# Vector engine normalises the layer-norm tiles, and the attention bias and exp are done in halves

### Which function is being tuned?

```python
def _layernorm(x, axis=-1, eps=1e-5):
    m = jnp.mean(x, axis=axis, keepdims=True)
    v = jnp.var(x, axis=axis, keepdims=True)
    return (x - m) / jnp.sqrt(v + eps)

# second attention: 16 query heads of 64, one shared key/value head, a null key, causal
sim = jnp.einsum('bhid,bjd->bhij', q, k)
rel = dynamic_pos_bias(n, ...)                # [heads, n, n], depends on i - j only
sim = sim + attn_bias[None]                   # null bias and rel
sim = jnp.where(causal_mask[None, None], max_neg, sim)
attn = jax.nn.softmax(sim, axis=-1)
out = jnp.einsum('bhij,bjd->bhid', attn, v)
```

### Which lines change?

In the layer norm, `stC` becomes one DVE instruction, (x - mean) * rstd; the small product -mean * rstd on DVE and the 1024-wide ACT instruction go. In the heads, a step that has both 512-column halves does its bias addition and its Exp once per half. The first score matmul of the next step waits for the first half's addition alone, and each matmul with V for its own half's Exp. The buffer of the bias window is still given back by the second half's addition (`vbias = vh[1]`).

```diff
         def stC(lt):
             pa = lt % 2
             P.wait("vector", "S", bm[lt])
-            vbm[lt] = P.do("vector", lambda e, pa=pa: e.scalar_tensor_tensor(
-                lnscr[:, 4 * pa + 1:4 * pa + 2], lnscr[:, 4 * pa:4 * pa + 1],
-                -1.0, lnscr[:, 4 * pa + 3:4 * pa + 4],
-                op0=Alu.mult, op1=Alu.mult), inc="V")
-            P.wait("scalar", "V", vbm[lt])
-            cm_[lt] = P.do("scalar", lambda e, lt=lt, pa=pa: e.activation(
-                xn_tok[:, pa, :], stream[:, lt, :], AF.Identity,
-                bias=lnscr[:, 4 * pa + 1:4 * pa + 2],
-                scale=lnscr[:, 4 * pa + 3:4 * pa + 4]), inc="S")
+            cm_[lt] = P.do("vector", lambda e, lt=lt, pa=pa: e.tensor_scalar(
+                xn_tok[:, pa, :], stream[:, lt, :], lnscr[:, 4 * pa:
+                                                          4 * pa + 1],
+                lnscr[:, 4 * pa + 3:4 * pa + 4],
+                op0=Alu.subtract, op1=Alu.mult), inc="V")
...
                 def emit_av(m, ti=ti, h=h, qh=qh):
                     qc0m = max(0, m // 4 - 2 * qh)
                     par = m % 2
-                    P.wait("tensor", "S", exp_d[(ti, m)])
                     if m == 0 and ti > 0:
                         P.wait("tensor", "V", rb_done_t[ti - 1])
                     lastm = 0
                     for l in range(qc0m, 2):
+                        P.wait("tensor", "S", exp_d[(ti, m)][l])
...
-                    else:
-                        P.wait("tensor", "V", stt_prev)
                     for l in range(qc0l, 2):
                         if mt == 0 and ti > 0:
                             P.wait("tensor", "V", rbq[(ti - 1, l)])
+                        if mt > 0:
+                            P.wait("tensor", "V",
+                                   stt_h[(ti, mt - 1)].get(l, stt_prev))
...
-                    swrev = bass.AP(arC, SWBASE + s * 2048 + par * 1024
-                                    + w - 1, [[10240, 128], [-1, w]])
-                    vbias = P.do("vector", lambda e, qc0l=qc0l, w=w,
-                                 swrev=swrev, bbuf=bbuf:
-                                 e.scalar_tensor_tensor(
-                        bbuf[:, soff + qc0l * 512:soff + 1024],
-                        psA[:, soff + qc0l * 512:soff + 1024],
-                        -CSTAB, swrev, op0=Alu.add, op1=Alu.add), inc="V")
+                    sw0_ = SWBASE + s * 2048 + par * 1024 + w - 1
+                    vh = {}
+                    for l in range(qc0l, 2):
+                        wseg = 512
+                        swrev = bass.AP(arC, sw0_ - (l - qc0l) * 512,
+                                        [[10240, 128], [-1, wseg]])
+                        vh[l] = P.do("vector", lambda e, l=l, swrev=swrev,
+                                     bbuf=bbuf: e.scalar_tensor_tensor(
+                            bbuf[:, soff + l * 512:soff + l * 512 + 512],
+                            psA[:, soff + l * 512:soff + l * 512 + 512],
+                            -CSTAB, swrev, op0=Alu.add, op1=Alu.add),
+                            inc="V")
+                    vbias = vh[1]
                     swm_p[(ti, mt)] = vbias
+                    stt_h[(ti, mt)] = vh
                     stt_prev = vbias
...
-                    P.wait("scalar", "V", vbias)
                     if (ti, mt - 2) in et_free:
                         P.wait("scalar", "T", et_free[(ti, mt - 2)])
+                    eh = {}
+                    for l in range(qc0l, 2):
+                        P.wait("scalar", "V", vh[l])
+                        eh[l] = P.do("scalar", lambda e, l=l, par=par,
+                                     bbuf=bbuf: e.activation(
+                            etv2(s, par, l * 512, l * 512 + 512),
+                            bbuf[:, soff + l * 512:soff + l * 512 + 512],
+                            AF.Exp), inc="S")
                     exp_pp = exp_prev
-                    exp_prev = P.do("scalar", lambda e, qc0l=qc0l, par=par,
-                                    bbuf=bbuf: e.activation(
-                        etv2(s, par, qc0l * 512, 1024),
-                        bbuf[:, soff + qc0l * 512:soff + 1024], AF.Exp),
-                        inc="S")
-                    exp_d[(ti, mt)] = exp_prev
+                    exp_prev = eh[1]
+                    exp_d[(ti, mt)] = eh
```

More of the change, by code:

```diff
@@ L344, in ln_tiles_pipe, with stA @@
             lts = list(range(NLT))
-        am, bm, cm_, dm, vbm = {}, {}, {}, {}, {}
-        def stA(lt, prev2=None):
+        am, bm, cm_, dm = {}, {}, {}, {}
+        def stA(lt):
             pa = lt % 2
@@ L354, in stA @@
             P.wait("vector", "V", v1)
-            if prev2 is not None:
-                P.wait("vector", "S", cm_[prev2])
             am[lt] = P.do("vector", lambda e, pa=pa: e.bn_aggr(
@@ L365, in stB @@
             if prev2 is not None:
-                P.wait("scalar", "V", vbm[prev2])
+                P.wait("scalar", "V", cm_[prev2])
             s0 = P.do("scalar", lambda e, pa=pa: e.activation(
@@ L379, in stC @@
             P.wait("vector", "S", bm[lt])
-            vbm[lt] = P.do("vector", lambda e, pa=pa: e.scalar_tensor_tensor(
-                lnscr[:, 4 * pa + 1:4 * pa + 2], lnscr[:, 4 * pa:4 * pa + 1],
-                -1.0, lnscr[:, 4 * pa + 3:4 * pa + 4],
-                op0=Alu.mult, op1=Alu.mult), inc="V")
-            P.wait("scalar", "V", vbm[lt])
-            cm_[lt] = P.do("scalar", lambda e, lt=lt, pa=pa: e.activation(
-                xn_tok[:, pa, :], stream[:, lt, :], AF.Identity,
-                bias=lnscr[:, 4 * pa + 1:4 * pa + 2],
-                scale=lnscr[:, 4 * pa + 3:4 * pa + 4]), inc="S")
+            cm_[lt] = P.do("vector", lambda e, lt=lt, pa=pa: e.tensor_scalar(
[3 more added lines that the diff above has]
+                op0=Alu.subtract, op1=Alu.mult), inc="V")
         def stD(lt):
             base = 2048 + (lt % 2) * 1024
-            P.wait("tensor", "S", cm_[lt])
+            P.wait("tensor", "V", cm_[lt])
             for j in range(8):
@@ L413, in ln_tiles_pipe @@
             if i + 1 < len(lts):
-                stA(lts[i + 1], lts[i - 1] if i >= 1 else None)
+                stA(lts[i + 1])
                 stB(lts[i + 1], lts[i - 1] if i >= 1 else None)
@@ L1225, in hstream @@
             swm_p = {}
+            stt_h = {}
             sw_marks = {}
@@ L1375, in hstream @@
                         P.wait("vector", "T", trb0)
-                        P.wait("vector", "S", exp_d[(ti, mt - 2)])
+                        P.wait("vector", "S", exp_d[(ti, mt - 2)][1])
                         if s == 1 and odd_dma:
```

### Where does the old version spend its time?

How to read it: one execution, slowest core, us unless ns; L and a number is a source line. 1 busy time by engine, 2 the same in 40 slices (tenths; PEclk the granted TensorE clock), 3 DMA queues, 4 the chain that set the end, 5 groups by cost and what they waited for, 6 DMA issues and landing times.

```text
span 4425.1 us, 33620 instructions; the slowest of 8 cores (4368.2 to 4425.1 us)
## 1 busy us (share of the span) xinstructions
PE 3022.4 (68%) x10103; PEld 1001.5 (23%) x10242; DVE 1300.7 (29%) x2182; ACT 1442.2 (33%) x1802; POOL 459.8 (10%) x801
## 2 busy tenths in 40 slices
PE   3456887278872689899465556666666662699888
PEld 1123221032221233334220111111111121234333
DVE  3433002120035311211423334443444375311211
ACT  2430895008952201201203333343433333211210
POOL 0000000000000011011001111111111130011011
PEclk8668555685555899889665555555555575799899
DMA  4002004940000234234238799879988700234343
GB/s 99 3 3 31 21 0 48 109 61 11 0 10 20 86 114 138 91 114 129 27 28 69 61 72 71 75 66 74 75 72 71 79 1 20 86 133 136 114 143 130
DMA packets 85845, 297.84 MB, mean 67 GB/s; under 512 B 15138, under 2 KB 15282, under 8 KB 84904
## 3 DMA queue, kind: packets, MB, share of 16 engines
q0 software_dynamic: 78288, 276.67, 42.1%
q1 hardware_dynamic: 7384, 19.01, 1.2%
HBM read 313.51 MB, written 29.49 MB: 78 GB/s over the span
## 4 chain that ended last, share of the span: by engine, by line
PE 47%; DMA 18%; ACT 13%; DVE 11%; issue 7%; another core or an unknown queue 3%; DVEq 1%; POOL 0%; ACTq 0%; SPq 0%; POOLq 0%
DMA arC<-tbl 16%; PE psA L1041 13%; ACT arC L816 6%; PE psA L1093 6%; PE psB L1093 6%; PE psA L805 4%; PE psB L759 4%; DVE arD L1328 2%; PE psA L1165 2%; ACT xn_tok L385 2%; PE psB L394 1%; PE psB L805 1%; ACT arA L1050 1%; PE psB L1290 1%
## 5 line engine op out<-in xcount | busy, mean ns | idle before, releaser
L1041 PE MATMUL psA<-xnT,arC 128*128 128x512 bf16 x2256 | 587.1, 423 | 5.0 <-issue 2.9
L1310 PE MATMUL psA<-arA,arB 64*128 64x512 bf16 x640 | 328.4, 604 | 237.0 <-DVE arA L1328 135.3
L1050 ACT ACTIVATE arA<-psA,b1T_s 128x512 bf16<-128x512 f32 x256 | 175.8, 687 | 897.4 <-PE psA L1041 897.3
L1290 PE MATMUL psB<-arC,arB 128*65 128x512 bf16 x640 | 345.1, 621 | 126.2 <-ACT arC L1343 125.1
L816 ACT ACTIVATE arC<-psA,cm 128x2048 bf16<-128x2048 f32 x128 | 251.6, 1966 | 296.3 <-PE psB L805 281.2
L1059 DVE TENSOR_TENSOR arA<-arA,psB 128x512 bf16<-128x512 bf16 x256 | 176.0, 688 | 492.2 <-ACT arA L1050 492.2
L1041 PEld LDWEIGHTS psA<-xnT,arC 128*128 128x128 bf16 x2304 | 240.5, 107 | 337.3 <-issue 150.2
L1093 PE MATMUL psA<-arB,arA 128*128 128x512 bf16 x1136 | 300.3, 386 | 12.2 <-ACT arA L1050 9.4
L1248 POOL DMA_DIRECT2D arC<-tbl x384 | 206.7, 539 | 914.1 <-DVE arA L1328 458.1
L1093 PE MATMUL psB<-arB,arA 128*128 128x512 bf16 x1120 | 298.1, 386 | 1.4
L1328 DVE SCALAR_TENSOR_TENSOR arD<-psA,arC 128x1024 f32<-128x1024 f32 (+1 forms) x192 | 200.8, 1046 | 301.1 <-DMA arC<-tbl 165.8
(11 more groups left out here) (249 smaller groups left out, 2770.6 us busy)
## 6 DMA issues: line engine op xcount, KB each, us to landing
arC<-w_b POOLq DMA_DIRECT2D x128, 512.0 KB, 5.2
arB<-w_b POOLq DMA_DIRECT2D x128, 512.0 KB, 5.6
arC<-tbl POOLq DMA_DIRECT2D x256, 256.0 KB, 10.3
w_b<-W_t POOLq DMA_DIRECT2D x2, 8192.0 KB, 130.6
arC<-tbl POOLq DMA_DIRECT2D x128, 128.0 KB, 8.4
stream<-x SPq DMA_DIRECT2D x16, 512.0 KB, 23.1
arC<-ws_b POOLq DMA_DIRECT2D x16, 512.0 KB, 5.2
arB<-ws_b POOLq DMA_DIRECT2D x16, 512.0 KB, 5.0
```

Of the source, the lines that this page charges most:

```text
L1041: e.matmul(psA[:, ts(m, 512)], w1sl(buf, m, k), xnT[:, k, ts(lc, 512)], start=(k == 0), stop=(k == 7)), inc="T")
L1050: e.activation(hid[:, e_i, m, :], psA[:, ts(m, 512)], AF.Gelu, bias=bias[0][:, bias[1]: bias[1] + 1], scale=1.0), inc="S")
L1290: e.matmul(psB[0:65, soff + l * 512:soff + l * 512 + 512], vtok[:, m, :], etv2(s, par, l * 512, l * 512 + 512), start=(m == 0), stop=False ...
L1310: e.matmul(psA[:, soff + l * 512:soff + l * 512 + 512], ksrc[base:base + 64, ts(mt)], qT[base:base + 64, h // 2, qh * 1024 + l * 512:qh * ...
```

### How long did it take before?

| what | value |
|---|---|
| time, median of 3 runs | 4474.59 us (4436.04 to 4617.43) |
| profiled execution: time | 4426.61 us |
| profiled execution: span of its slowest core | 4425.1 us |
| busy PE / DVE / ACT / POOL | 68% / 29% / 33% / 10% |
| in the stretch 2500 to 3000 us (heads of the second attention) | PE 313.22, DVE 199.32, ACT 191.64 us busy of 500; PE clock granted 0.50; DMA engines 0.85 busy, 71 GB/s |
| in the stretch 3000 to 3500 us | PE 323.15, DVE 202.73, ACT 196.07 us busy of 500; PE clock granted 0.50; DMA engines 0.90 busy, 74 GB/s |
| chain that ended last: largest part | DMA arC<-tbl, 16% of the span |

### What did the forecast say?

Bias-window fetches were taken to bound the heads, DVE in series the layer norm. Longer loop +10, waits -15 to -30, layer norm -13 to +31, stated sum -18 to +26 us, near nothing: 4445 us, range 4395 to 4495.

### Faster or slower?

New time over old: 0.9953, so close to no change.

| what | before | with the change |
|---|---|---|
| time, median of 41 runs each | 4427.48 us (4389.41 to 4627.41) | 4395.07 us (4376.13 to 4607.64) |
| ratio to before | | 0.9953 (95% interval 0.9937 to 0.9968), about -21 us |

The kernel is faster by half a per cent, well inside 2%.

The account below looks back on a forecast made before the run.

Parts of the forecast that it names:

- a sum of -18 to +26 us: Whole kernel: longer fetch loop, waits given back in the heads and layer norm taken together, called near nothing.
- +10 for the longer loop: Heads: two half additions take 0.15 us more per fetch loop, over 64 loops +10 us, part perhaps hidden.
- -30 for the waits: Heads: a fifth of the additions' waits on PE, on both output buffers, given back by the split, -15 to -30 us.
- -13 for the layer norm: Layer norm: lower end of -13 to +31 us for 64 tiles, at 3.15 to 3.85 us per tile against 3.36.
- the bias-window fetch sets the pace of the heads: Heads: a stream's loop is 10.24 us of DMA and 1.24 us of DVE, covering two steps of that stream.
- The strongest way to the other side: Heads: window fetches overlap better, each of 256 full-width steps loses 0.69 us, -177 us, 4270 us; faster by over 2% 0.07.
- DVE would do the layer norm all in series: Layer norm: about 2.5 us of DVE work per tile plus the new instruction's 0.65 to 1.35 us, 3.15 to 3.85 us.

### Why was the prediction right, and by how much it was off?

The prediction was that nearly nothing would change, by a sum of -18 to +26 us, and that the time would be 4445 us, with a range from 4395 to 4495 us. The measured ratio is 0.9953 (0.9937 to 0.9968), or -21 us, and the median 4395.07 us. The mechanism and the class, within 2%, were right. That the median lies inside the range is luck: it is 0.07 us above its lower end. The sum itself was added up wrongly at its lower end: +10 for the longer loop, -30 for the waits and -13 for the layer norm give -33 us, not -18 (which takes only -15 for the waits). The measured -21 us lies outside the sum as stated and inside the one added up rightly.

**Main cause.** The change is worth so little because the heads go at the pace of the window fetch, and what the split takes from the additions' waits for PE comes back as waits for the fetch: with the split alone, 121 us less and 120 us more in the mean of the 8 cores. What gain there is comes, as far as is shown, from the layer norm, where a 1.24 us instruction on ACT became one of 0.81 us on DVE and the transposes and the copy left the loop. With the layer-norm part alone the kernel had a ratio of 0.9961 (0.9929 to 0.9992), about -17 us, of which the traces account for 11.5: a tile goes every 3.16 us instead of 3.36. With the head part alone it had 0.9975 (0.9943 to 1.0006), about -11 us, an interval that holds 1. In its trace the heads, against those in the trace of the kernel before, were 4 us shorter on cores 4 to 7 and 11 us longer on cores 0 to 3. So a gain of the head part with full fetches is not shown.

**That the bias-window fetch sets the pace of the heads: right, and strongly.** With the fetches cut to 64 columns, and every instruction on the engines kept, the kernel took 0.9282 (0.9218 to 0.9346) of the time, a window landed after about 3 us instead of 10 us, and the heads took 885.9 us instead of 1192.2 (mean of the 8 cores). This is why a change of the addition and of Exp, which rearranges 256 full-width steps, is worth so little.

**That the split makes the fetch loop longer, by 0.15 us and 10 us in all: mis-sized.** It was worked out from the durations of single instructions, 2 x 0.689 - 1.224 us. The two halves follow each other with no wait between them and overlap: the pair takes 1.29 us. From the landing of a window to the next fetch it is 1.98 us after and 1.92 before. The term is 0.06 x 64 = 4 us, an estimate from these rows.

**That the split gives back 15 to 30 us where the additions wait for PE: not contradicted in size, wrong in kind.** It was taken as a fifth of those waits. In fact some 65% of them went. With the full change 97 of 120 us came back as waits for the fetch (mean of cores 4 to 7), with the split alone nearly all of it (120 of 121 us, mean of the 8 cores). With short fetches, where the stage repeats within 0.5 us, the whole split gained 12.6 us; the split of the addition alone 2.6 us and that of Exp alone 6.2 us. There PE runs without a gap through the full-width steps, 1.96 us each, and what gets shorter is mostly the start of each of 16 pairs of tasks, from 4.17 to 3.50 us. How much of that survives under the full fetch stays open: the times (-11 us, interval -25 to +3 us) allow nothing as well as all of it.

**The strongest way to the other side, 0.69 us saved in each of 256 steps, 4270 us: rightly held unlikely.** Even with the fetch out of the way nothing of the kind appeared, since PE then has no idle time within the full-width steps.

**That DVE would do the layer norm all in series, 3.15 to 3.85 us per tile: the lower end came true.** The new instruction was bounded by 0.65 and 1.35 us and the rest put at 2.5 us; they are 0.81 and 2.35 us, together 3.16 us. The account of the limit was off: DVE idles 0.21 to 0.26 us per tile, waiting for rstd, so the loop runs through ACT's Ln and Exp, not through DVE's own work alone. The Trainium skill, page "VectorE: DVE Perf Modes", section "The perf-mode tier table", gives an fp32 `tensor_scalar` from SBUF the 2x mode and an fp32 `tensor_tensor` only the 1x mode. The trace agrees in the direction: 1024 columns take 0.81 us here, against 1.22 us for the bias addition of 1024 columns, which has a second tensor (it is a `scalar_tensor_tensor` and reads PSUM, a case that the table does not list).

**The absolute time.** More than half of the distance between 4445 and 4395 us is no effect of the change. The forecast lies between the median of three runs (4474.59 us) and the profiled execution (4426.61 us), and the kernel before had a median of 4427.48 us when it was timed 41 times. By the ratio, some 21 us are the gain itself.

### What carries over to other kernels?

When an engine's idle time is shortened in a stage whose chain runs through a transfer, look for the wait to come back under the transfer's name: the two numbers to compare are the idle that ended on the engine and the idle that ended on the DMA, before and after. Price a split by the duration of the pair, not by twice the half, and ask whether the engine that is to profit has any gap in the steady state; here only the starts of tasks had one. To find how much a small rearrangement is worth under a noisy, transfer-bound stage, take the transfer away first: the heads then repeated within 0.5 us, and parts of 3 and 6 us could be told apart.

### What did the runs show of the hardware?

Two additions of 512 columns with no wait between them take 1.29 us together (0.685 us is the mean of one, so they overlap by 0.08 us). Two Exps of 512 columns take 1.15 us behind a whole addition (0.63 us is the duration of one, so they overlap by 0.11 us), and 1.23 us behind two half additions: there the second Exp has to wait for the second half. The first row is of the kernel with Exp alone split and short fetches, the second of the kernel with both split and short fetches, core 5:

```profile
2618.34 1.15 ACT L1348 ACTIVATE arC<-arD 128x512 bf16<-128x512 f32 x2 [0.41 <-DVE arD L1329]
```

```profile
2609.89 1.27 DVE L1333 SCALAR_TENSOR_TENSOR arD<-psA,arC 128x512 f32<-128x512 f32 x2
...
2610.65 1.23 ACT L1352 ACTIVATE arC<-arD 128x512 bf16<-128x512 f32 x2
```

The two additions end at 2611.16 us, and the second Exp, which ends at 2611.88 us and lasts 0.63 us, starts at about 2611.25 us. The Trainium skill, page "ScalarE: Activation LUTs", section "What ACT_TABLE_LOAD costs", puts the overlap of back-to-back ACTIVATEs at about 93 ns. The first row agrees, within the rounding.

A window of 256 KB landed after 10.1 us and one of 16 KB, into the same 128 partitions, after 3.2 us (core 7; 9.6 and 2.7 us on core 5); the share of time in which the DMA engines were busy fell from 0.87 to 0.17 (core 7, 2300 to 3100 us):

```profile
core 7: us, PE busy (x) PEld busy (x) DVE busy (x) ACT busy (x) POOL busy (x), PEclk, DMA share, GB/s
2300.00:3100.00 800.00, 510.13 (x986) 87.21 (x986) 322.36 (x346) 311.84 (x368) 140.76 (x263) 0.50 0.87 72
```

and with short fetches:

```profile
2300.00:3100.00 800.00, 657.59 (x1304) 113.80 (x1303) 422.77 (x453) 410.17 (x483) 184.06 (x344) 0.50 0.17 10
```

The granted clock stayed at 0.50, the lower of the two levels (1.2 GHz), also where PE was busy for 82% of the stretch, so the 306 us by which the heads got shorter came from the waits and none of it from the clock.
